# Unread turns of the identity on TensorE at the waits around the stage borders of a perceiver layer

## The diff under test

A helper, `turn_unread`, issues a number of transposes of the identity (128 x 128, float32) into a place in PSUM that nobody reads and that the next real work overwrites. It is called at 26 places, with 326 turns beyond the 140 that were there: before or after the steps at which TensorE waits near the start and end of each stage. `hold_clock` is replaced by the helper, with 79 turns for 64 and 48 for 40 and two new places behind them. In the self-attention stage the projection of the second tile moves out of its loop, so that turns stand behind it, and a wait for copies of an earlier group stands ahead of the first turns there. Nothing that is read changes.

```diff
--- before.py
+++ after.py
@@ -22,6 +22,12 @@
     pe.matmul(out, left_hi, right_hi, start=first, stop=False)
     pe.matmul(out, left_hi, right_lo, start=False, stop=False)
     return pe.matmul(out, left_lo, right_hi, start=False, stop=last)
+
+
+def turn_unread(pe, place, ident, count):
+
+    for _ in range(count):
+        pe.transpose(place, ident[:, :], ident[:, :])
 
 
 class Memory:
@@ -340,15 +346,20 @@
                         elif not first:
                             q_transposes(i - 1, HG - 1, False)
                         if n >= 2:
+                            if first and n == 2:
+                                turn_unread(pe, ps_xt[0][:, 0:P], ident, 20)
                             through_wk(i, n - 2, first)
                         elif not first:
                             through_wk(i - 1, n + HG - 2, False)
                     if first:
                         pe.wait_ge(w_lo, PIECES)
                 each_block(pe, block_of)
+                turn_unread(pe, ps_xt[0][:, 0:P], ident, 6)
                 q_transposes(BLOCKS - 1, HG - 1, False)
                 through_wk(BLOCKS - 1, HG - 2, False)
+                turn_unread(pe, ps_xt[0][:, 0:P], ident, 9)
                 through_wk(BLOCKS - 1, HG - 1, False)
+                turn_unread(pe, ps_xt[0][:, 0:P], ident, 8)
 
             @block.scalar
             def _(act):
@@ -811,6 +822,8 @@
                         keys(i, k + 1, range(0, 1))
                         turn_factors(i, k)
                         keys(i, k + 1, range(1, 2))
+                    if not within(i, k + 1):
+                        turn_unread(pe, ps_keys[1][:, 0:P], ident, 7)
                     pe.wait_ge(turned_lo, b + 2)
                     for g in range(HG):
                         done = pe.matmul(ps_turn[g // 2][:, g % 2 * L:(g % 2 + 1) * L], spread[:, g, :],
@@ -819,6 +832,8 @@
                             done.then_inc(factor_turned, 1)
                     if within(i, k + 1):
                         keys(i, k + 1, range(1 if within(i, k - 1) else 2, FIRST))
+                    if not within(i, k + 1):
+                        turn_unread(pe, ps_keys[1][:, 0:P], ident, 38)
                     pe.wait_ge(factor_out, 2 * b + 2)
                     for t in range(ST):
                         for g in range(HG):
@@ -835,6 +850,8 @@
                     if within(i, k + 1):
                         keys(i, k + 1, range(FIRST, UNITS))
                         scores(i, k + 1)
+                    if not within(i, k + 1):
+                        turn_unread(pe, ps_keys[1][:, 0:P], ident, 9)
                     pe.wait_ge(probs_lo, ST * b + ST)
                     pe.wait_ge(rows_lo, b + 1)
                     pe.wait_ge(row_parts_in[k % 2], 16 * ROLES * (i + k // 2 + 1))
@@ -864,6 +881,7 @@
                 pe.wait_ge(last_kept, 1)
                 scores(0, 0)
                 by_pairs(pe, one, 1)
+                turn_unread(pe, ps_keys[1][:, 0:P], ident, 8)
 
             @block.scalar
             def _(act):
@@ -1140,7 +1158,7 @@
 
 
 def project_values(nc, x, wo, wqkv_t, wo_groups, wo_places, values_scratch, values_stored, wv_hl, u_in, x_res,
-                   first_norm, first_moments, first_piece, minus_half, eps):
+                   first_norm, first_moments, first_piece, ident, minus_half, eps):
 
 
     B, Q, M = x.shape
@@ -1278,16 +1296,24 @@
                             done.then_inc(y_ready, 1)
 
                 def block_of(i):
+                    first = isinstance(i, int) and i == 0
                     for n in range(HG):
+                        if first and n == 0:
+                            turn_unread(pe, ps_o[2][:, 0:P], ident, 13)
                         through_wv(i, n)
+                        if first and n == 1:
+                            turn_unread(pe, ps_y[1][:, 0:P], ident, 10)
                         if n >= 1:
                             through_wo(i, n - 1)
+                            if first and n == HG - 1:
+                                turn_unread(pe, ps_o[0][:, 0:P], ident, 30)
                         elif after(i, n, 1):
                             through_wo(i - 1, HG - 1)
-                    if isinstance(i, int) and i == 0:
+                    if first:
                         pe.wait_ge(w_lo, HG)
                 each_block(pe, block_of)
                 through_wo(LAST, HG - 1)
+                turn_unread(pe, ps_o[0][:, 0:P], ident, 8)
 
             @block.scalar
             def _(act):
@@ -1668,8 +1694,10 @@
                     done.then_inc(out_ready, 1)
 
                 x_transposes(0)
+                turn_unread(pe, ps_s[:, 0, 0:P], ident, 20)
                 for u in range(UNITS):
                     unit(0, u)
+                turn_unread(pe, ps_s[:, 0, 0:P], ident, 12)
                 for n in range(LAST):
                     group = finished_group(n)
                     x_transposes(n + 1)
@@ -1714,10 +1742,14 @@
                                          start=c == 0, stop=c == MC - 1)
                     done.then_inc(r_ready, 1)
 
+                pe.wait_ge(out_copied, QUARTERS * (GROUPS - 1))
+                turn_unread(pe, ps_o[0][:, 0:P], ident, 20)
                 score(LAST, 0)
                 project(0, EARLY)
                 score(LAST, 1)
-                for n in range(1, RING):
+                project(1, EARLY)
+                turn_unread(pe, ps_o[0][:, 0:P], ident, 16)
+                for n in range(2, RING):
                     project(n, EARLY)
                 weigh(GROUPS - 1, 0)
                 weigh(GROUPS - 1, 1)
@@ -1728,16 +1760,23 @@
                     project(n, LATE)
                 pe.wait_ge(rows_in, 48)
                 pe.wait_ge(out_copied, QUARTERS * GROUPS)
+                unread = ps_o[1][:, P:2 * P]
+                turn_unread(pe, unread, ident, 10)
                 for n in range(RING, TILES):
                     project(n, EARLY + LATE)
                     if n == RING:
                         turn(0)
+                        turn_unread(pe, unread, ident, 13)
                     turn(n - 3)
                     route(n - 4)
+                unread = ps_m[0][:, 0:P]
                 for n in range(TILES - 3, TILES):
                     turn(n)
+                    turn_unread(pe, unread, ident, 2)
                     route(n - 1)
+                    turn_unread(pe, unread, ident, 3)
                 route(TILES - 1)
+                turn_unread(pe, unread, ident, 6)
 
             @block.scalar
             def _(act):
@@ -2489,21 +2528,21 @@
                                 [w[0:depth(m), m, :] for w in w2_hl[j % 2]], m == 0, m == FC - 1)
                         done.then_inc(y_ready, 1)
 
-                def hold_clock(transposes):
-                    for _ in range(transposes):
-                        pe.transpose(ps_y[1][:, 0:P], ident[:, :], ident[:, :])
-
-                hold_clock(36)
+                unread = ps_y[1][:, 0:P]
+                turn_unread(pe, unread, ident, 36)
                 routing.count(pe, ps_h[0])
-                hold_clock(64)
+                turn_unread(pe, unread, ident, 79)
                 routing.invert(pe, ps_h[1])
-                hold_clock(40)
+                turn_unread(pe, unread, ident, 48)
                 turn(0)
+                turn_unread(pe, unread, ident, 11)
                 pe.wait_ge(routing.added_ready, 1)
                 for j in range(SLOTS):
                     hidden_layer(j)
                     if j + 1 < SLOTS:
                         turn(j + 1)
+                    if j == 0:
+                        turn_unread(pe, unread, ident, 14)
                     if j >= 1:
                         output_layer(j - 1)
                 output_layer(SLOTS - 1)
@@ -2743,7 +2782,7 @@
                 first_moments = first_mem.sbuf("moments", [P, 2, 2], side="right")
                 first_piece = first_mem.sbuf("piece", [P, M // P, 2 * P], side="right")
                 project_values(nc, a["x"], a["wo"], a["wqkv_t"], wo_groups, wo_places, values_scratch, values_stored,
-                               wv_hl, u_in, x_res, first_norm, first_moments, first_piece, minus_half, eps)
+                               wv_hl, u_in, x_res, first_norm, first_moments, first_piece, ident, minus_half, eps)
             mixed = kept.sbuf("mixed", [P, M // P, B, Q])
             raw, constants = self_attend_and_project(nc, a["wqkv_t"], first, first_norm, first_piece, a["wproj_t"], a["bproj"],
                                                      a["gate_t"], a["gate_b"], a["bias"], a["experts"], mem, x_res, mixed, logits, x_rows, out, ident, minus_half, eps)
```

## The computation

```python
x = x + cross_attention(layernorm(x), ctx)   # 16 heads of 128; q = rmsnorm(x @ Wq, gq), k = rmsnorm(ctx @ Wk, gk)
                                             # out = softmax(q k^T / sqrt(128)) (ctx @ Wv) @ Wo
x = x + self_attention(layernorm(x))         # 16 heads of 32 over groups of tokens, Wqkv, Wproj, bproj
x = x + experts(layernorm(x))                # gate picks 2 of 8 experts, softmax of the 2 scores;
                                             # silu(x @ w1^T + b1) @ w2^T + b2, 352 hidden units
```

## Baseline

| what | value |
|---|---|
| time, median of 3 (lowest, highest) | 2402.97 us (2402.2, 2408.56) |
| the profiled execution | 2406.13 us, span 2404.3 us |
| TensorE busy | 2320.8 us, 97% of the span, 13919 matmuls |
| VectorE, ScalarE, GpSimd busy | 64%, 48%, 47% |
| mean granted TensorE clock (1 is full) | 0.984 |

### One profiled run, no edit

How to read it: one execution, slowest core, us unless ns; L and a number is a source line. 1 busy time by engine, 2 the same in 40 slices (tenths; PEclk the granted TensorE clock), 3 DMA queues, 4 the chain that set the end, 5 groups by cost and what they waited for, 6 DMA issues and landing times. The chain is left out here.

```text
span 2404.3 us, 43822 instructions
## 1 busy us (share of the span) xinstructions
PE 2320.8 (97%) x13919; PEld 2002.9 (83%) x13919; DVE 1549.1 (64%) x4071; ACT 1156.6 (48%) x2259; POOL 1118.9 (47%) x958
## 2 busy tenths in 40 slices
PE   6999999999999999999999999979999999899997
PEld 5888878888888888888888888868888888688996
DVE  6555556666666666666666666664444776767774
ACT  4333345555555555555555555553332344416664
POOL 3444446656666656666656666600000211216774
PEclk9999999999999999999999999989999999989999
DMA  4534342222222222222222222365543200455665
GB/s 140 162 117 130 116 140 79 80 79 87 88 89 79 79 79 88 89 87 79 79 79 88 89 87 79 120 196 142 149 133 83 63 2 6 165 187 98 115 112 83
DMA packets 215086, 242.93 MB, mean 101 GB/s; under 512 B 13536, under 2 KB 165088, under 8 KB 213728
## 3 DMA queue, kind: packets, MB, share of 16 engines
q1 hardware_dynamic: 204704, 217.68, 28.9%
q0 software_dynamic: 10304, 24.22, 5.9%
HBM read 153.55 MB, written 88.31 MB: 101 GB/s over the span
## 5 line engine op out<-in xcount | busy, mean ns | idle before, releaser
L874 ACT ACTIVATE a_k_sq<-a_ps_keys 128x512 f32<-128x512 f32 x516 | 307.9, 597 | 248.9 <-PE a_ps_keys L24 199.6
L942 DVE TENSOR_REDUCE a_k_ms<-a_k_sq 128x4 f32<-128x512 f32 x512 | 344.4, 684 | 128.5 <-ACT a_k_sq L874 122.4
L22 PE MATMUL a_ps_keys<-keys_wk_hi,a_ctx_t_hi 128*128 128x512 f32 x1024 | 408.7, 399 | 0.0
L23 PE MATMUL a_ps_keys<-keys_wk_lo,a_ctx_t_hi 128*128 128x512 f32 x1024 | 403.6, 394 | 0.0
L24 PE MATMUL a_ps_keys<-keys_wk_hi,a_ctx_t_lo 128*128 128x512 f32 x1024 | 403.0, 394 | 0.0
L1100 POOL TENSOR_TENSOR a_k_rstd<-a_k_var,all_minus_half 128x16 f32<-128x16 f32 x128 | 371.8, 2904 | 10.4
L24 PEld LDWEIGHTS a_ps_keys<-keys_wk_hi,a_ctx_t_lo 128*128 128x128 f32 x1024 | 192.2, 188 | 45.2
L22 PEld LDWEIGHTS a_ps_keys<-keys_wk_hi,a_ctx_t_hi 128*128 128x128 f32 x1024 | 192.8, 188 | 41.4 <-ACT a_k_sq L874 0.6
L23 PEld LDWEIGHTS a_ps_keys<-keys_wk_lo,a_ctx_t_hi 128*128 128x128 f32 x1024 | 192.4, 188 | 39.0
L886 ACT ACTIVATE kept_x_res<-a_ps_turn 128x512 f32<-128x512 f32 x128 | 75.0, 586 | 236.9 <-PE a_ps_turn L847 236.9
L1000 DVE TENSOR_TENSOR a_turned_parts<-a_ps_scores,a_turned_parts 16x256 fp32r<-16x256 f32 x64 | 26.4, 413 | 246.1 <-ACT a_turned_parts L891 246.1
(11 more groups left out here) (349 smaller groups left out, 6700.8 us busy)
## 6 DMA issues: line engine op xcount, KB each, us to landing
scores_scratch<-q_staged SPq DMA_DIRECT2D x64, 512.0 KB, 4.5
values_scratch<-kept_x_res SPq DMA_DIRECT2D x64, 512.0 KB, 3.0
ahead_u_in<-values_scratch SPq DMA_DIRECT2D x64, 512.0 KB, 5.2
keys_early<-scores_scratch SPq DMA_DIRECT2D x32, 512.0 KB, 3.3
a_q_in<-scores_scratch SPq DMA_DIRECT2D x32, 512.0 KB, 3.5
a_rows_in<-in_ctx_rows SPq DMA_DIRECT2D x64, 256.0 KB, 3.2
all_raw<-in_experts SPq DMA_DIRECT2D x8, 1473.5 KB, 9.0
keys_early<-in_ctx_t SPq DMA_DIRECT2D x32, 258.0 KB, 3.6
```

What stands on the lines that cost most here:

```text
L22: pe.matmul(out, left_hi, right_hi, start=first, stop=False)
L23: pe.matmul(out, left_hi, right_lo, start=False, stop=False)
L874: act.activation(k_sq[place][:, :], ps_keys[place][:, :], ACT.Square, scale=float(P) ** -0.5).then_inc(keys_squared, 1)
L942: dve.tensor_reduce(out, k_sq[place][:, :].rearrange("p (h d) -> p h d", h=4), AX_X, ALU.add).then_inc(keys_summed, 1)
```

## A guess before measuring

TensorE, busy for 97% of the span, was taken to bound the kernel. Low-clock stretches were to return 19 us, less about 5 for swallowed gains, partly filled waits and overruns: 2389 us, between 2381 and 2398.

## On the chip

About level: a run takes 0.27% less time than it did.

| | before | after |
|---|---|---|
| time, median (lowest, highest), 7 runs each | 2402.97 us (2400.31, 2409.72) | 2397.28 us (2394.01, 2398.68) |
| ratio after to before, 95% interval | | 0.9973 (0.9962 to 0.9985) |
| profiled execution, its span | 2406.13, 2404.3 us | 2397.52, 2395.8 us |
| mean granted clock | 0.984 | 0.994 |

The kernel became 5.7 us faster, 0.27%, where 14 us had been forecast; the time lies inside the range (2381 to 2398), and the chance for "within 0.3%" had been put at 0.11.

The account below looks back on a forecast made before the run.

Parts of the forecast that it names:

- 19 us of matmul time: Sum over stretches of low clock of what can come back, half of the time at the low clock: 19 us.
- the 5 us for hand-overs, waits and overruns: About 5 us taken off: gains swallowed by the next VectorE hand-over, barrier waits filled in part, turns that run over.
- the projection near 2064 us: Self-attention stage: 1.6 us to come back from the low clock near 2064 us.
- near 2160 and 2173 us: Experts' stage: 1.6 us to come back near 2160 us and 1.7 us near 2173 us.
- near 1573 us: Last step of the weighted context: 2.5 us to come back from the low clock.
- Near 46 us: Stretch of low clock near 46 us: 1.5 us to come back.
- the wait of 3.67 us: Values stage: the 24 matmuls after it start over 5.06 us, later 2.77; the wait costs 2.3 us after ending.
- near 2083 us: Clock low (0.68) after the waits there; 2.7 us to come back, listed as near 2086 us.
- the other side: Turns at 0.152 us overrun waits counted at 0.112, putting 13 us on the path: about 2411 us; slower: 0.04.
- the end of the first stage: End of the queries stage, near 345 us: 1 us to come back from the low clock.
- near 1890 and 1622 us: 0.9 us to come back near 1890 us, and 2.3 to 2.8 us near 1622 us in the values stage.
- the first step of the values stage: Near 1586 us: nothing comes back, as the next wait, for the weights, swallows it.

## Afterwards

### Why the prediction was wrong in size and right in its mechanism

**The main cause.** The turns repaired the clock and the matmuls became nearly as much shorter as foretold, but nearly half of that went into longer waits and into the turns themselves. The prediction added up 19 us of matmul time to come back and took off 5 us for hand-overs that swallow it, for waits filled only in part and for turns that run over. In the profiles, the time in which a matmul other than a turn stands in the trace fell from 2302.9 to 2286.5 us, by 16.4 us, while the rest of TensorE's time up to its end grew from 87.3 to 94.9 us, by 7.6 us: 40 us of turns were added, and only 27 us of idle time went. That leaves 8.8 us between the two profiles and 5.7 us between the medians, because the profile before was a slow execution. So of the 8.3 us that are missing from 14, 2.6 are matmul time that did not come back, 2.6 are waits and turns beyond the 5 us, and 3.1 are the choice of the profile. A single profile stands on each side of this account, so its parts carry the spread of single executions.

**The step that failed: the 5 us for hand-overs, waits and overruns.** They were 7.6 us. The clearest case is the projection near 2064 us, for which 1.6 us had been kept in the sum. Its 18 matmuls took 1.6 us less, and TensorE then waited 1.75 us for ScalarE's softmax where it had waited 0.18 us: 30.11 to 30.14 us for this way in all eight profiles, with a repaired clock or not. In the experts' stage, near 2160 and 2173 us, the matmuls took 2.5 us less and waits and turns 2.0 us more; in the last step of the weighted context, near 1573 us, it was 2.1 us less and 1.0 us more.

**Low time was not priced wrongly, but it was not always repaired.** Half of its length is nearly right for the matmuls themselves. In the eight profiles they ran for 4.8 to 52.6 us at the low clock, and their whole time went with it, 0.42 us for each of these us (correlation 0.99). The Trainium skill, "TensorE: Matmul & The Clock Gate", in "HAM oscillation — how this bites in real kernels", prices low time at one half of its length; for the matmuls these traces nearly agree, with 0.42. For the time of the kernel less is left: among 26 executions of the kernel before, 0.001 of mean clock, 2.4 us at half price, went with 1.36 us (correlation -0.81), or 0.28 us for each us at the low clock. Among the 56 executions of the seven changed kernels, each taken against the mean of its kernel, it was 1.8 us. With all the turns the mean granted clock rose from 0.9845 to 0.9943, 47 us less at the low level, for 6.2 us: 0.13 us for each. That is less again, as turns had to be added for it, and as part of the low time had been waits: of 68 us at the low clock up to TensorE's end in the profile before, matmuls ran in 53. Near 46 us, where 1.5 us were expected, 20 turns filled the first wait and not the second, of 1.9 us, behind it, and the clock fell in the same place.

**Priced from one execution.** The stretches of low clock move and change in length from one execution of the same program to the next: with no turns there, the way past the wait of 3.67 us took 38.96 us in one profile and 37.64 in another, that past the wait near 2083 us 24.97, 24.98 and 23.43 us. The profile that the sum was read from, 2406.13 us, was 3.3 us slower than the median of 26 executions. And turns do not always prevent a fall: near 2083 us, where 2.7 us were expected, it came back in two of five profiles with turns (25.95 and 25.96 us against 22.5 to 23.3), which leaves 0.3 us on average. The Trainium skill, "TensorE: Matmul & The Clock Gate", in "What's actually happening", calls the number of slow matmuls after a kernel's start run-variable for the same kernel; these traces show such variation in the middle of a kernel too, with the spreads above.

**Turns on the path.** The prediction had this as what might lead to the other side, at up to 13 us; it was real and small. 7 turns stood behind the wait that ends last, and cost 0.63 us; 48 turns ran in part at the low clock, at 0.163 us each on average, and held up the gathered rows. Taking the 7 out and 12 of the 48 gave back 0.6 and 1.0 us in the profile, and with the turns of the first stage out too the kernel took 2393.84 us, 3.4 us below the whole change, with intervals that overlap.

**What the forecast did not have.** It expected 1 us of gain at the end of the first stage. In both profiles with all turns there this way took 3.2 us more than in those without: 1.6 to 1.9 us because the last transfers landed later, ahead of a copy in VectorE's order that TensorE waits for, and the rest because the clock fell in the matmuls behind the border. The timed runs show less of it: with the turns of the first stage alone out, the kernel took 2395.46 us against 2397.28, with intervals that overlap. In both profiles, a fetch of 16384 bytes of instructions lay among those transfers, in none of the profiles without the delay. The Trainium skill, "Runtime: NRT & Kernel Launch", in "Instruction fetch mechanics", has engines refilled in blocks of 16 KiB, 256 instructions; the size agrees with the trace. By that rule the 651 added instructions shift the later fetches of TensorE's program; the pages of the profile agree, with 50 fetches on that queue after and 48 before. That the fetch is what delays the transfers is argued from its place and not shown: with the first 20 turns out the delay was gone in the profile, though the fetch still came at 340.65 us, and the median, 2396.95 us, stayed. The cause of the delay stays open.

**What was right.** The mechanism: 30 turns alone, ahead of one wait, kept the clock up behind it, and the way past it took 36.38 us against 38.96 and 37.64 without turns there; over all profiles it is 2.2 us less, at the edge of the 2.3 to 2.8 forecast. The timed runs, at 2402.35 us, could not resolve that (at most 2.2 us of gain). The two places near 1890 and 1622 us came within 0.6 us of the forecast. That the first step of the values stage would gain nothing came true without its reason being tested: the clock fell there all the same, to 0.83. The turns cost 0.11 us each at the full clock, as taken. The direction was right, and the size was 5.7 us of 14.

### What to carry to other kernels

Filling TensorE's waits with unread turns pays only where TensorE is what limits the work behind the wait; look first whether the next hand-over takes the gain back, and put the turns ahead of the wait that ends last, in a number that still fits at the low clock. Afterwards, count the time of the real matmuls and the rest of TensorE's time apart: here 16.4 us came back in the first and 7.6 us were lost in the second, which neither the busy share nor the mean clock shows. Price a stretch of low clock from several executions, never from one: single profiles here differed by up to 9 us where the medians differed by less than 1. Four of the ten ways on which turns were added gave 5.7 us back in the mean of the profiles and the other six together lost 2.1 us, and the lowest median was measured with 62 turns fewer.

### What the runs showed that was not expected

- A program on one core with nothing changed varies by 12.4 us (2397.32 to 2409.75 in the runs of before), and its mean granted clock from 0.982 to 0.988 in 26 executions goes with it; the four long ways on which the clock stays up agree within 0.3 us in eight profiles.
- The clock fell in the experts' stage behind 79 turns and a wait of 0.99 us: the matmuls after it have 46 columns each, and their groups of 8 went from 1.04 to 1.90 us. The granted clock of these 10 us was 0.66.
- Adding instructions to TensorE moved a fetch of 16384 bytes from 350 to 341 us, among transfers that VectorE waits for. They ended 1.8 us later than before; that the fetch is the reason is not shown.
